# Set-up work moved into the preceding stage, and stage pairs merged, in an eight-layer transformer kernel

## What was changed

Loads and fills lose their own blocks. A class `LateLoads` only keeps a list; `norm_stage` and `turn_stage` take such lists and a POOL program, issue the loads on SP and run the fills on POOL inside their block, and whoever needs the data waits for it. The gelu bias is added by DVE beside `gelu_up`, so that `gelu_down` has two terms. In the retrieval the copies of x come ahead of the rank scalings, and the first tile of group 1 is projected and 22 steps of its choice done before chunk 0; the slots of group 0 move by 26 chunks. Memory attention has one semaphore for each fill. Its last projection, and the projection behind the rotary attention, start with what is already normalised. Product, rotation and parts of the rotary attention become one stage, worked sequence by sequence. Masks are made, and the expert weights split, by POOL during the norm and the attention. Product, ranking and token split of the experts become one stage. The sparse attention and the tree are not touched.

```diff
+class LateLoads:
+    def __init__(self, st, name, loads):
+        self.loads, self.total, self.landed = loads, 16 * len(loads), st.sem(name)
+    def issue(self, sp):
+        for to, of in self.loads:
+            sp.dma_start(to, of).then_inc(self.landed, 16)
...
 def norm_stage(nc, core, name, src, eps=LN_EPS, use_mean=True, gain=None, shift=None, first=None,
-               dst=None, turn=True):
+               dst=None, turn=True, loads=(), prepare=None):
...
+                for late in loads:
+                    late.issue(sp)
+            if prepare is not None:
+                block.gpsimd(prepare)
...
-        loads = Loads(nc, st, "landed", [(w_qkv[:, :], I["qkv_aug"])])
-        set_stage(nc, "lin_padding", [(qT[D:P, :], 0.0)])
-        set_stage(nc, "lin_padding_k", [(kT[D:P, :], 0.0)])
-        norm()
-        loads.arrive()
+        loads = LateLoads(st, "landed", [(w_qkv[:, :], I["qkv_aug"])])
+        def padding(pool):
+            nc.gpsimd.memset(qT[D:P, :], 0.0)
+            nc.gpsimd.memset(kT[D:P, :], 0.0)
+        norm(loads=(loads,), prepare=padding)
...
+        def add_bias(dve):
+            dve.wait_ge(loads.landed, loads.total)
+            nc.vector.tensor_tensor(core.xn[:, :, :], core.xn[:, :, :], rows_of(b2[:, :], T), ALU.add)
...
                       [(lambda t: hT[:, 0, t * P:(t + 1) * P], w2[:, 0, :]),
-                       (lambda t: hT[:, 1, t * P:(t + 1) * P], w2[:, 1, :]),
-                       (lambda t: core.ones[0:1, :], b2[:, :])], D,
+                       (lambda t: hT[:, 1, t * P:(t + 1) * P], w2[:, 1, :])], D,
...
             g, at_chunk = n // PER_GROUP, n % PER_GROUP
+            if g == 0:
+                at_chunk += AHEAD
...
                 turn(0)
+                project(first_tile[1])
+                sims(first_tile[1])
...
                 split_mid(0)
+                copy_pk(first_tile[1])
+                copy_sims(first_tile[1])
...
-                chosen = None
+                chosen = choose(first_tile[1])
+                for _ in range(AHEAD - CHOOSE_AT):
+                    next(chosen)
...
+AHEAD = CHOOSE_AT + 22
...
-                pe.wait_ge(mask_cast, 2)
-                pe.wait_ge(pad_set, 6)
+                pe.wait_ge(loads.landed, loads.total)
                 make_q(0)
...
-                project(B - 1, heads)
+                project_last()
...
+                    for j in range(TERMS):
+                        pe.wait_ge(normed, 2 * (HEADS * b + 2 * j + 2))
+                        for c in range(CH):
...
-            loads = Loads(nc, at, "landed", loads)
-            norm()
+            loads = LateLoads(at, "landed", loads)
+            norm(loads=(small_loads, loads))
...
+                for b in range(B + 2):
+                    if b < B:
+                        rotate(b)
+                    if 1 <= b <= B:
+                        subtract_first(b - 1)
+                    if b >= 2:
+                        subtract_second(b - 2)
...
                 for b in range(2, B):
+                    split_piece(pool, 2 * b - 4)
+                    split_piece(pool, 2 * b - 3)
                     pool.wait_ge(weighed, Q_HEADS * (b - 1))
                     fill_v(pool, b)
...
+            def split_piece(pool, i):
...
+                steps.do(nc.gpsimd.tensor_copy(w11[:, cols], x_w[:, i, :]))
+                steps.do(nc.gpsimd.tensor_tensor(x_w[:, i, :], x_w[:, i, :], w11[:, cols], ALU.subtract))
+                steps.do(nc.gpsimd.tensor_copy(w31[D:P, cols], w11[D:P, cols]))
+                steps.do(nc.gpsimd.tensor_copy(w22[:, cols], x_w[:, i, :]))
+                steps.do(nc.gpsimd.tensor_tensor(w31[0:D, cols], x_w[0:D, i, :], w22[0:D, cols], ALU.subtract))
...
-def top_two_stage(nc, core, name, scores, weight, experts, renorm):
+def top_two_stage(nc, core, name, scores, weight, experts, renorm, w, loads, split=None):
...
+                if split is not None:
+                    dve.wait_ge(cast, 1)
+                    nc.vector.tensor_tensor(x, x, part1[:, :], ALU.subtract).then_inc(less, 1)
...
-        loads_x.arrive()
-        split_tokens_stage(nc, "moe_split", x[:, :], x12, x13)
-        split_weights_stage(nc, "moe_weights", I["moe_w13"], w11, w22, w31, WIDE // 2)
```

More of the change, by code:

```diff
@@ L308, in turn_stage, with _ @@
         with nc.Block() as block:
+            if loads:
+                @block.sync
+                def _(sp):
+                    for late in loads:
+                        late.issue(sp)
+            if prepare is not None:
+                block.gpsimd(prepare)
             @block.tensor
@@ L393, in wide_product_stage @@
             (block.vector if engine == "vector" else block.scalar)(take)
+            if beside is not None:
+                block.vector(beside)
 def split_tokens_stage(nc, name, x, s12, s13):
@@ L1646, in toeplitz_stage, with _ @@
             lag_network_stage(nc, core, lags, w_pos, w_mid, w_out, a)
-            loads.arrive()
+            with nc.Block() as block:
+                @block.sync
+                def _(sp):
+                    sp.wait_ge(loads.landed, loads.total)
             made, copied, multiplied, vec, gps, crossed = (
@@ L1776, in top_two_stage @@
         rank = st.sb("rank", [P, T, E])
-        vec, shifted, exped, consts = (st.sem(n) for n in ("vector_steps", "shifted", "exped", "consts"))
+        vec, made, shifted, exped, consts, cast, less = (
+            st.sem(n) for n in ("vector_steps", "made", "shifted", "exped", "consts", "cast", "less"))
+        if split is not None:
+            x, x_loads, s12, s13 = split
+            part1 = st.sb("part1", [P, x.shape[1]], BF16)
+            part2 = st.sb("part2", [P, x.shape[1]], BF16)
         with nc.Block() as block:
+            if split is not None:
+                block.sync(x_loads.issue)
             @block.gpsimd
@@ L1796, in _ @@
                 steps = Steps(dve, vec)
+                if split is not None:
+                    dve.wait_ge(cast, 1)
+                    nc.vector.tensor_tensor(x, x, part1[:, :], ALU.subtract).then_inc(less, 1)
+                for n, (t0, t1) in enumerate(batches):
+                    dve.wait_ge(made, n + 1)
+                    steps.add(nc.vector.tensor_copy(scores[:, t0:t1, :],
+                                                    core.psum[:, n, 0:(t1 - t0) * E].rearrange("p (t e) -> p t e", e=E)))
+                steps.settle()
                 steps.do(nc.vector.tensor_reduce(peak[:, :], scores, AX.X, ALU.max))
                 nc.vector.tensor_tensor(scores, scores, over(peak[:, :], E), ALU.subtract).then_inc(shifted, 1)
+                if split is not None:
+                    dve.wait_ge(cast, 2)
+                    dve.wait_ge(less, 1)
+                    nc.vector.tensor_tensor(s13[D:P, :], x[D:P, :], part2[D:P, :], ALU.subtract)
                 dve.wait_ge(exped, 1)
@@ L2198, in _, with fetch, first_part, second_part @@
-                place(copy, k_parts, 1, 1, 1)
+                def fetch(b):
+                    for t in range(b * CH, (b + 1) * CH):
+                        act.wait_ge(made, t + 1)
+                        copy(qkv[:, t, :], ps[:, t % 8, 0:5 * D]).then_inc(copied, 1)
+                def first_part(b):
+                    act.wait_ge(rotated, b + 1)
+                    copy(part[0][:, of(b), :], x(b)).then_inc(first, 1)
+                def second_part(b):
+                    act.wait_ge(less, b + 1)
+                    copy(part[1][:, of(b), :], rest[:, of(b), :]).then_inc(second, 1)
@@ new lines, in rotary_experts_stage @@
+        x = st.sb("x_twice", [P, COLS])
+        x12, x13 = st.sb("x12", [P, COLS], BF16), st.sb("x13", [P, COLS], BF16)
+        loads_x = LateLoads(st, "x_landed", [(x[half * D:(half + 1) * D, :], core.xnT[0:D, :]) for half in range(2)])
+        top_two_stage(nc, core, "router_top", router[:, :, :], weight[:, :, :], EXPERTS, "sum", w_r, late,
+                      (x[:, :], loads_x, x12, x13))
+        gated_experts_stage(nc, core, weight, core.xn, ((w11, x12), (w22, x12), (w31, x13)), w2, late)
```

353 lines of the change are left out of this document (214 added, 139 removed).

## The computation

```python
h = concat([patch_embed(x), txt], axis=1)         # (4, 576, 64)
h = h + linear_attention_and_gelu_mlp(norm(h))    # cumsum attention, w1, gelu, w2 + b2
h = h + product_key_retrieval(norm(h))            # see below
h = h + toeplitz(norm(h))                         # rfft, multiply, irfft of length 1152, gating
h = h + rotary_attention_and_8_experts(norm(h))   # 4 query heads, 2 kv heads; top 2 of 8
h = h + sparse_attention(norm(h))
h = h + tree_of_depth_7(norm(h))
h = h + sigmoid_attention(norm(h))
h = h + top_2_of_4_relu_experts(norm(h))
```

```python
scores, idx = top_k(sim, 16)                      # sim: two halves, 8 heads, 64 keys each
index = idx[0][..., :, None] + 64 * idx[1][..., None, :]
score = scores[0][..., :, None] + scores[1][..., None, :]
final_scores, pk_idx = top_k(score, 16); final_scores = softmax(final_scores)
```

## Baseline

| | us |
|---|---|
| median of three runs | 4401.82 |
| profiled execution | 4401.02 |
| its span | 4399.3 |
| PE busy in the span | 3578.5 (81%) |
| DVE busy | 2730.3 (62%) |
| ACT busy | 1390.0 (32%) |
| POOL busy | 360.0 (8%) |
| mean granted clock of PE | 0.894 |

### Its profile

The page is one execution under the profiler, slowest core; times in us unless marked ns, Lnnn a source line. Parts: engine busy times, 40 slices in busy tenths (PEclk is TensorE's granted clock), DMA queues, the critical chain, the costliest instruction groups (busy, mean ns, idle before and its releaser), DMA issues. The chain is left out here.

```text
span 4399.3 us, 54286 instructions
## 1 busy us (share of the span) xinstructions
PE 3578.5 (81%) x16546; PEld 2034.3 (46%) x16546; DVE 2730.3 (62%) x7378; ACT 1390.0 (32%) x2512; POOL 360.0 (8%) x363
## 2 busy tenths in 40 slices
PE   5528889999999999999799967866678461899777
PEld 4325554544444454444355545543456341344354
DVE  3368878877887888555366641135544456999812
ACT  2203444444444444444232221014232134100023
POOL 1000000000000000000100001202000000344500
PEclk8669999999999999999899987978789575999968
DMA  0102343434343433544000020000000003000000
GB/s 7 53 10 70 93 106 83 98 90 98 82 103 87 94 84 82 116 110 101 21 25 22 22 78 0 0 4 1 13 19 1 0 0 86 14 0 0 0 7 6
DMA packets 140947, 207.80 MB, mean 47 GB/s; under 512 B 35104, under 2 KB 119657, under 8 KB 135469
## 3 DMA queue, kind: packets, MB, share of 16 engines
q1 hardware_dynamic: 140717, 205.03, 19.5%
HBM read 115.66 MB, written 10.03 MB: 29 GB/s over the span
## 5 line engine op out<-in xcount | busy, mean ns | idle before, releaser
L951 PE MATMUL psum<-pk_W,pk_kv 128*128 128x512 f32 (+1 forms) x2560 | 1204.8, 553 | 10.0 <-issue 9.9
L1182 DVE SCALAR_TENSOR_TENSOR pk_W<-psum,pk_E 128x512 f32<-128x512 f32 (+1 forms) x1280 | 811.6, 634 | 440.2 <-ACT pk_E L1049 407.1
L1049 ACT ACTIVATE pk_E<-psum 128x512 f32<-128x512 f32 (+1 forms) x1280 | 708.8, 554 | 1005.0 <-PE psum L941 1001.7
L951 PEld LDWEIGHTS psum<-pk_W,pk_kv 128*128 128x128 f32 x2560 | 466.5, 191 | 173.2 <-issue 27.0
L940 PE MATMUL psum<-pk_stack,pk_spread 128*128 128x512 bf16 (+1 forms) x1280 | 462.4, 361 | 90.0 <-DVE pk_W L1182 54.1
L2642 PE MATMUL psum<-tree_w,tree_x 128*128 128x512 bf16 x1728 | 384.6, 382 | 110.9 <-PEq L120 90.6
L941 PE MATMUL psum<-pk_stack,pk_spread 128*128 128x512 bf16 (+1 forms) x1280 | 460.1, 359 | 0.0
L940 PEld LDWEIGHTS psum<-pk_stack,pk_spread 128*128 128x128 bf16 x1280 | 125.0, 98 | 444.4 <-DVE pk_W L1182 349.2
L2713 DVE COPY_PREDICATED leaf_acc<-leaf_path,psum 128x512 f32<-128x512 uint32 x468 | 310.5, 729 | 5.6 <-PE psum L2642 3.3
L2642 PEld LDWEIGHTS psum<-tree_w,tree_x 128*128 (+1 forms) x1728 | 168.6, 99 | 313.2 <-issue 123.3
L941 PEld LDWEIGHTS psum<-pk_stack,pk_spread 128*128 128x128 bf16 x1280 | 125.7, 98 | 241.9 <-issue 232.1
(11 more groups left out here) (558 smaller groups left out, 4880.9 us busy)
## 6 DMA issues: line engine op xcount, KB each, us to landing
pk_kv<-in_kv SPq DMA_DIRECT2D x40, 2048.0 KB, 7.8
pk_stack<-pk_parts SPq DMA_DIRECT2D x768, 64.0 KB, 2.5
pk_stack<-pk_marks SPq DMA_DIRECT2D x256, 64.0 KB, 2.6
peer_soft_kv<-peer_kept SPq DMA_DIRECT2D x32, 288.0 KB, 2.7
peer_kept<-pk_made SPq DMA_DIRECT2D x32, 256.0 KB, 2.1
tree_weights_x<-in_tree_w SPq DMA_DIRECT2D x32, 256.0 KB, 4.5
pk_stack<-pk_parts SPq DMA_DIRECT2D x192, 32.0 KB, 2.0
dft_cos<-in_cos SPq DMA_DIRECT2D x1, 2596.5 KB
```

The costliest lines, as they stand in the source:

```text
L951: nc.tensor.matmul(ps[:, 4, 0:N], kv[:, k % 2, c, :], W[:, n % 3, 0:N], start=(c == 0), stop=(c == CHUNKS - 1)).then_inc(acc_done, 1)
L1049: nc.scalar.activation(E[:, n % 2, 0:width(k)], ps[:, 2 + n % 2, 0:width(k)], ACT.Exp).then_inc(e_made, 1)
L1182: nc.vector.scalar_tensor_tensor(W[:, n % 3, 0:width(k)], ps[:, n % 2, 0:width(k)], TOP + 0.5, E[:, n % 2, 0:width(k)], ALU.is_gt, ALU.mul ...
```

## Timing with the edit

Faster: a run takes 3.1% less time than it did.

The changed kernel took 4261.68 us (median of 4 runs, 4256.32 to 4270.32), beside 4399.84 (4 runs) for the kernel before: a ratio of 0.9687 (95% interval 0.9667 to 0.9707). The forecast was 4263.

The account below looks back on a forecast made before the run. TensorE is busy 81%, but the kernel is a string of blocks, each starting when the last engine leaves the one before. Terms summed to 138.5 us off 4401.0: 4262.5, or 4263 on the median's scale; range 4245 to 4290.

Parts of the forecast that it names:

- Set-up under norms: Norm and transpose borders: loads and POOL fills moved inside the norm's or transpose's block save 34.4 us in sum.
- Toeplitz loads: Toeplitz layer's start: table loads issued inside the norm's block let the product start 13 us earlier, ends 4 and 13.5.
- Gelu bias: gelu_down: bias as one vector addition beside gelu_up cuts 31.2 us to 9.2, a gain of 22 if the clock holds.
- The first rival: gelu_down stays at half clock: 4263 + 11.7 = 4275 us; chance 0.14.
- Retrieval: Retrieval stage: rank scalings moved 3.3 us, a block removed 0.3, 26 freed chunks 2; 5.6 in the sum.
- The early choice: Retrieval: choosing the first group-1 tile during the first stack wait frees 26 chunks; 2 us kept, ends -8 and +12.
- Memory attention: Memory attention: first scores no longer wait for all fills, 13 us; last projection mostly ahead of the last normalisation, 6.6.
- Rotary: Rotary attention: per-sequence front 9.7 us, masks made earlier 3.9, output projection 6.3; 19.9 in the sum.
- POOL's weight pieces: Rotary attention: four expert weight pieces on POOL, 5 us each, cost nothing, or up to 20 without idle cover.
- the third rival: POOL and vector take turns: front loses 5 us, weight pieces up to 20, some 16 likely, 4279 us; chance 0.13.
- Experts: Mixture of experts: weight and token splits moved, experts start at 3196.9, a gain of 24 us, ends 20 and 26.
- The slower side: Retrieval loop: half clock spreads there from gelu_down, 4563 us if it held for 300 us; chance 0.02.

Follow-up runs that it names:

- the two experiments on it: Changed kernel without choosing the first group-1 retrieval tile ahead of chunk 0: 4269.17 us; changed kernel with jobs 7 and 8 transposed earlier: 4250.35 us.
- The experiment on the order: Changed kernel with the router stage reordered, ranking ahead of the token split and the exponential ahead of the casts: 4266.22 us.

## Review

### Why the prediction was right, and where it was not

The time is 1.3 us off, and the largest deviation in the table above is 3.2 us. The deviations, added up without their signs, come to some 19 us, so that the close total is cancelling in part, and so luck. The mechanism, that a block costs what its last queue still does, agrees with the landmarks and was tested where set-up went back into blocks of its own and where the Fourier tables left the norm's block. The steps one by one:

- **Set-up under norms.** Back in blocks of its own, the set-up of norms and transposes costs 52.1 us, or some 48.5 without the stretches that differed by themselves. Of the terms that hold it (34.4, 13 for the Toeplitz loads, 3.9 for the rotary masks), that experiment undoes what the expectation put at 46. The cover has a small price: the first transpose gave 5.4 of 5.8, because beside POOL's fills one vector step of the norm took 0.70 us (at 14.53), where before it had taken 0.18. Elsewhere a landmark gave less because a product ahead of it ran at half clock: gelu_up gave 0.3 of 1.5, because lin_proj took 6.33 us with the clock at 0.50, where before it had taken 4.65; the signature scores gave 3.2 of 4.1, with 6.48 us for the product ahead of them, where the same 10 matmuls had taken 4.48.
- **Toeplitz loads.** The product starts 15.1 us after the first load (2543.72 to 2558.78), with 16 foretold. SP's issues end it, as foretold: they run to 2558.23, while PE's transposes are done by 2555.9. What was not foretold is that the clock falls to 0.50 at the start of the product, behind 2.93 us in which PE is idle: the product takes 14.83 us instead of 13.14. In the eight profiled executions with 2.8 to 3.3 us of idle time there it took 14.8 to 15.6 us, in the four with 0.9 to 1.0 (the kernel before among them) 13.1. So the term is 12.0 and not 13.
- **Gelu bias.** 9.12 us at clock 1.00 and a gain of 22.2 in the profiled execution. The step that took the 80-matmul row for a stage that does not fall was too strong: in four of nine profiled executions that had the stage without the bias products it took 14.8 to 15.4 us, in five 9.12. The term is 22 or 16, by chance, and that the profiled execution shows 22 is luck. The first rival, put at a loss of 11.7, was right in kind and costs about half of that.
- **Retrieval.** Norm loads, block and rank scalings gave 6.4 of 6.9. The early choice gave 0.6 at most (291.4 less 290.8) instead of 2, and PE waits 8.5 us ahead of job 7 and 9.5 ahead of job 8, with some 8 foretold. The reason given, the stack's transfers, is shown by the two experiments on it.
- **Memory attention.** 12.9 and 8.0, for 13 and 6.6. Only 10 matmuls (2.40 us) stay behind the last normalisation.
- **Rotary.** The front gave 15.7, for 13.6: 26.8 us from product to first transpose, with 28 foretold. POOL's weight pieces took some 5.6 us each and delayed no value copy, so that step held. But they were costed at nothing, and beside them vector's last two operations of a sequence took 1.07 and 1.48 us instead of 0.69 and 0.21; the stretch of the heads came out 1.7 us longer. The rows look like taking turns. Vector's operations start 0.75 us apart where POOL is idle (2885.11, 2885.86) and 0.99 beside POOL's copies (2894.48, 2895.47), which come at 1.01 each: a vector operation is longer by about the length of a copy, and a copy by about that of a vector operation. The small operation of 1.48 us ends at 2961.36, when POOL's subtraction does (2961.28). The Trainium skill, SBUF — State Buffer, section "Who interferes with whom", has the two engines exclude each other; the rows agree. In the front that is 2.4 us of vector time where the third rival had 5, and for the weight pieces 1.7 where it had up to 20, because few operations met. That rival has the right cause and the wrong price.
- **Experts.** 20.8, for 24. The step that failed is the landing of the copies of x, which the prediction put at 3174, 4.5 us behind the start of the router product at 3169.48. In the timeline of the kernel before, SP issues them 1.9 us ahead of that product:

```profile
3167.61 1.18 SPq L159 DMA_DIRECT2D rot_x_twice<-xnT  x2
```

Now issue and product share a block (3065.60 and 3065.65), and the first cast starts 8.1 us after the product's start. That is 3.6 us later than reckoned. The block that went away gives 1.5 of it back at the router product (2.2, for 0.7). PE's wait ahead of the first expert is 24.03 us, where some 20 were foretold. The experiment on the order shows what else was there: vector's ranking stood behind the landing.
- **The slower side.** The half clock did not spread to the retrieval loop (0.99).

### What to carry to other kernels

Where a kernel is a string of blocks, set-up costs what its own queue needs, and next to nothing when it lies in a block whose other engines are busy for longer: read each border for the engine that comes last, and sum those. Work that is freed inside a loop pays only if the next transfer can start earlier too; check its turnaround before counting it. And when an edit makes a transfer share a block with its user, count the head start that the transfer loses.

### What the runs showed that was not expected

The granted clock falls to 0.50 (1.2 GHz) while the profile shows PE without a pause, and in some executions of the same code and not in others. The windows of 3 us inside gelu_down, shown above, set the same 80 matmuls side by side: PE is busy for 3.00 of 3.00 us both in the changed kernel (135 to 138) and in the kernel with the ranking moved (132 to 135, 135 to 138), and does 30 matmuls at clock 1.00 in the one and 16 at 0.50 in the other. The Trainium skill, TensorE: Matmul & The Clock Gate, section "HAM oscillation — how this bites in real kernels", puts falls of the clock down to PE standing idle between groups of products. The rows of these falls disagree: the only idle time is the 0.94 us at the stage's start, and it is the same where the clock holds. (The Toeplitz product above, whose clock falls behind 2.93 idle us, is another case.) The stretches in which this was seen are fp32 products of 64 output columns: lin_proj took 4.65, 6.4 or 8.8 us, gelu_down 9.1 or some 15, the Toeplitz output product 9.1 or 15.4. This accounts for differences of up to some 6 us per stage between executions of one kernel. Other untouched stretches, such as that of the rotary heads, differ by some 3 us or more. The total of a single execution cannot settle an edit worth less than that, which is why stages rather than totals were compared above. What decides whether a given execution falls stays open.
